# MLP stage: adapters packed per pair of sequences, two pairs of gate/up banks in half 0, side work in single pieces, another order of first loads

### Which function is being tuned?

```python
# B=8 sequences, N=128 tokens, H=512, F=1376, RANK=16, SCALE=0.5
def lora_add(base, inp, A, B):
    Ab = A[layer_idx][lora_indices]          # one adapter per sequence
    Bb = B[layer_idx][lora_indices]
    t = jnp.einsum('bri,bni->bnr', Ab, inp)
    return base + jnp.einsum('bor,bnr->bno', Bb, t) * SCALE
gate = lora_add(jnp.einsum('bnh,fh->bnf', x, W_gate), x, A_gate, B_gate)
up   = lora_add(jnp.einsum('bnh,fh->bnf', x, W_up), x, A_up, B_up)
act  = jax.nn.silu(gate) * up
down = lora_add(jnp.einsum('bnf,hf->bnh', act, W_down), act, A_down, B_down)
x = x + down
# then: x += attention with a paged cache (rotary tables and mask are prepared beside the MLP),
#       x += x @ w_eff.T, w_eff quantised with a codebook (also prepared beside the MLP),
#       x += x @ weight[adapter].T
```

### Which lines change?

The adapter factors are held apart from the weights (`la`, `wb`). The adapter product of a chunk works on two sequences at a time: 2 x 16 ranks, and high, low and high parts stacked on 96 partitions, so that one matmul of 256 columns takes the place of the three parts. Half 0 alternates between two pairs of banks for gate and up. The side work runs in one piece per chunk (`STAGES`), partly on ScalarE. The first loads are one piece of x, the gate half of the first weights, the rest of x, the up half; the adapters come after, all issued by GpSimd for the gate, up and down products, four sequences at a time. The tail chunk uses 96 rows instead of zero padding. Page copies are spread otherwise. Attention and the last two blocks are unchanged, but for page copies in its first units.

```diff
+STACK = 96
+PAIR = 2 * RANK
...
-PARTS = {1: ((1, 2),), 2: ((1, 3), (1, 4)), 3: (), 4: ((2, 0), (2, 1)), 5: ((2, 2), (2, 3)), 6: ((2, 4),), 7: (),
-         8: ((3, 0), (3, 1)), 9: ((3, 2), (3, 3)), 10: ((3, 4),)}
+STAGES = {FC - 1 + i: divmod(i, 3) for i in range(3 * C)}
...
-        gate_ps, up_ps = o_ps[:, :], proj_ps[:, :]
         lad_ps = ring0[:, :]
         seq_ps = [sc0[:, 0, :], sc0[:, 1, :], sc1[:, 0, :], sc1[:, 1, :]]
+        gated_ps = [[o_ps[:, :], proj_ps[:, :]], seq_ps[2:4]]
...
+        def bank_of(n):
+            return n % 2 if n < FC else 0
+        def wait_w(engine, q):
+            engine.wait_ge(S["w_hi"], q + 2)
+            engine.wait_ge(S["w_lo"], q + 2)
...
-            load_w(0)
+            load_x_chunk(0, 0)
+            load(w_raw[:, 0, 0:C * P], ins["WguT"][0, :, 0:C * P], w_first[0])
+            load_x_chunk(0, 1)
+            load_x_chunk(0, 2)
+            load_x_chunk(0, 3)
+            load(w_raw[:, 0, C * P:], ins["WguT"][0, :, C * P:], w_first[1])
             load_w(1)
+            sp.wait_ge(S["idx_in"], 48)
+            for b in range(B):
+                load(wd_raw[:, 0:2, :].rearrange("p a n -> p (a n)")[:, b * 2 * C * RANK:(b + 1) * 2 * C * RANK],
+                     ins["AguT"][bass.ds(adapter(b), 1), :, :].rearrange("a p n -> (a p) n"), S["la_in"])
             load_w(2)
             load_w(3)
-            sp.wait_ge(S["xl_set"], C)
-            load(xT_raw, ins["xT"][:, :, HT:], S["xT_in"])
-            load(x_sb[:, 0:HALF, :], ins["x"][0:HALF].rearrange("b t n -> t b n"), x_in[0])
             for b in range(B):
                 load(lbd[b * RANK:(b + 1) * RANK, :],
                      ins["BdT"][bass.ds(adapter(b), 1), :, :].rearrange("a r f -> (a r) f"), S["lbd_in"])
...
+            for q in range(4, 2 * FC):
                 load_w(q)
...
+                if q == 4:
+                    for c in range(C):
+                        load_x_chunk(1, c)
+                if q == 6:
+                    load(x_sb[:, 0:HALF, :], ins["x"][0:HALF].rearrange("b t n -> t b n"), x_in[0])
                 if 8 <= q < 11:
                     load_wd(q - 8)
...
+                if q == 11:
+                    load_group(0)
+                if q == 12:
+                    load_wd(3)
...
+                if q in (15, 18, 21):
+                    store_group(q // 3 - 5)
+                    load_group(q // 3 - 4)
+                copy_keys(4)
+            for n in range(3):
+                load_wd(CH + n)
...
+            pool.wait_ge(S["idx_in"], 48)
+            def load_adapters(hf):
+                for b in range(hf * HALF, (hf + 1) * HALF):
+                    n = B * NPP + b
+                    a = pool.value_load(idx[0:1, n:n + 1], min_val=0, max_val=15)
+                    pool.dma_start(lb[b * RANK:(b + 1) * RANK, :, :],
+                                   ins["BguT"][bass.ds(a, 1), :, :, :].rearrange("a r k f -> (a r) k f")).then_inc(adapter_in[hf], 16)
+                    pool.dma_start(lad[:, b, 0:FC - 1, :],
+                                   ins["AdT"][bass.ds(a, 1), :, :, :].rearrange("a p c r -> (a p) c r")).then_inc(adapter_in[hf], 16)
+                    pool.dma_start(lad[0:FTAIL, b, FC - 1, :],
+                                   ins["AdTt"][bass.ds(a, 1), :, :].rearrange("a p r -> (a p) r")).then_inc(adapter_in[hf], 16)
+            load_adapters(0)
...
+            for n in range(2, 2 * FC):
+                pool.wait_ge(S["w_hi"], n + 2)
+                copy_values(5)
...
+            def move_leaves(g):
+                act_e.wait_ge(S["leaf_step"], 2 * g + 1)
+                for n in range(4):
+                    i = act_e.activation(prep[:, 4 + n, :], prep[:, 4 + n, :], ACT.Identity, bias=small[:, 2 * n:2 * n + 1])
+                i.then_inc(S["leaf_step"], 1)
...
+            def high_wb(n):
+                hf, m = divmod(n, FC)
+                w = rows(m)
                 if m == 0:
-                    if hf:
-                        act_e.wait_ge(S["gate_up"], 2 * hf * FC)
-                elif m == 1:
-                    act_e.wait_ge(S["t_done"], 2 * hf + 2)
-                else:
-                    act_e.wait_ge(S["gate_up"], 2 * (hf * FC + m - 1))
-                if q == 1:
-                    act_e.wait_ge(S["lb_in"], B * 16)
-                act_e.activation(w_h[:, q % 2, :, 0:C, :], w_blocks(q % 2), ACT.Copy)
-                act_e.activation(w_h[:, q % 2, :, C, :], lb[:, :, m * P:(m + 1) * P], ACT.Copy).then_inc(S["w_hi"], 1)
+                    act_e.wait_ge(adapter_in[hf], 3 * HALF * 16)
+                if n >= 2:
+                    act_e.wait_ge(S["gate_up"], 2 * (n - 1))
+                for j in range(2):
+                    q = 2 * hf + j
+                    src = lb[q * PAIR:(q + 1) * PAIR, :, m * P:m * P + w]
+                    for r in (0, 1) if hf == 0 else (0, 1, q):
+                        i = act_e.activation(wb[r * PAIR:(r + 1) * PAIR, n % 2, j, :, 0:w], src, ACT.Copy)
+                i.then_inc(S["wb_hi"], 1)
...
             def lora_in(hf, k):
-                q = hf * CH
-                if k == 0:
-                    pe.wait_ge(S["w_hi"], q + 1)
-                    pe.wait_ge(S["w_lo"], q + 1)
+                pe.wait_ge(S["la_hi"], k + 1)
+                pe.wait_ge(S["la_lo"], k + 1)
                 if hf and k == 1:
                     pe.wait_ge(S["t_masked"], 4)
                 if hf and k == 0:
-                    pe.wait_ge(S["delta_copied"], 2)
+                    pe.wait_ge(S["delta_copied"], 1)
                 bank = ring[1][:, :] if hf else seq_ps[k]
                 for c in range(C):
-                    if k == 0:
+                    if hf and k == 0:
                         pe.wait_ge(S["xh_set"], C * hf + c + 1)
                         pe.wait_ge(S["xl_set"], C * hf + c + 1)
-                    i = three(bank, [((w_h[:, q % 2, k, c, :], w_l[:, q % 2, k, c, :]), (xT_h[:, c, :], xT_l[:, c, :]))],
-                              c == 0, c == C - 1)
+                    for j in range(2):
+                        ranks = slice((2 * hf + j) * PAIR, (2 * hf + j + 1) * PAIR)
+                        ts = slice(j * 2 * T, (j + 1) * 2 * T)
+                        a_h, a_l = la_h[:, k, c, ranks], la_l[:, k, c, ranks]
+                        for n, (a, x) in enumerate(((a_h, xT_h), (a_h, xT_l), (a_l, xT_h))):
+                            i = mm(bank[0:PAIR, ts], a, x[:, c, ts], start=c == 0 and j == 0 and n == 0, stop=c == C - 1 and j == 1 and n == 2)
                 i.then_inc(S["t_done"], 1)
+            def base(n, k):
+                m = n % FC
+                w = rows(m)
+                bank = gated_ps[bank_of(n)][k]
+                for c in range(C):
+                    if n == 0 and k == 0:
+                        pe.wait_ge(S["xh_set"], c + 1)
+                        pe.wait_ge(S["xl_set"], c + 1)
+                    three(bank[0:w, :], [((w_h[:, n % 2, k, c, 0:w], w_l[:, n % 2, k, c, 0:w]), (xT_h[:, c, :], xT_l[:, c, :]))],
+                          c == 0, False)
             def gate_base(n):
-                hf, m = divmod(n, FC)
-                q = hf * CH + m + 1
-                pe.wait_ge(S["w_hi"], q + 1)
-                pe.wait_ge(S["w_lo"], q + 1)
                 if n:
-                    pe.wait_ge(S["silu"], n)
-                three(gate_ps, [((w_h[:, q % 2, 0, c, :], w_l[:, q % 2, 0, c, :]), (xT_h[:, c, :], xT_l[:, c, :]))
-                                for c in range(C)], True, False)
+                    wait_w(pe, n)
+                    if n >= 2:
+                        pe.wait_ge(S["silu"], n if n >= FC else n - 1)
+                else:
+                    pe.wait_ge(S["w_hi"], 1)
+                    pe.wait_ge(S["w_lo"], 1)
+                base(n, 0)
             def up_base(n):
-                hf, m = divmod(n, FC)
-                q = hf * CH + m + 1
-                if n:
-                    pe.wait_ge(S["act_f"], n)
-                three(up_ps, [((w_h[:, q % 2, 1, c, :], w_l[:, q % 2, 1, c, :]), (xT_h[:, c, :], xT_l[:, c, :]))
-                              for c in range(C)], True, False)
+                if n == 0:
+                    wait_w(pe, 0)
+                if n >= 2:
+                    pe.wait_ge(S["act_f"], n if n >= FC else n - 1)
+                base(n, 1)
             def lora_out(n, k):
                 hf, m = divmod(n, FC)
-                q = hf * CH + m + 1
+                w = rows(m)
+                pe.wait_ge(S["wb_hi"], n + 1)
+                pe.wait_ge(S["wb_lo"], n + 1)
                 if m == 0:
                     pe.wait_ge(S["t_lo"], 3 * hf + k + 1)
-                three((gate_ps, up_ps)[k], [((w_h[:, q % 2, k, C, :], w_l[:, q % 2, k, C, :]), (tb_h[:, k, :], tb_l[:, k, :]))],
-                      False, True).then_inc(S["gate_up"], 1)
+                    pe.wait_ge(S["t_hi"], 2 * (3 * hf + k + 1))
+                for j in range(2):
```

(231 more changed lines are left out.)

312 lines of the change are left out of this document (129 added, 183 removed).

### What does the profiler show before the change?

The page is one execution under the profiler, slowest core; times in us unless marked ns, Lnnn a source line. Parts: engine busy times, 40 slices in busy tenths (PEclk is TensorE's granted clock), DMA queues, the critical chain, the costliest instruction groups (busy, mean ns, idle before and its releaser), DMA issues.

```text
span 1528.9 us, 29324 instructions
## 1 busy us (share of the span) xinstructions
PE 1434.5 (94%) x8014; PEld 1230.2 (80%) x8014; DVE 1163.2 (76%) x2800; ACT 939.4 (61%) x1860; POOL 493.7 (32%) x678
## 2 busy tenths in 40 slices
PE   3998999788999899999999999999999999999988
PEld 2776887667788788888878887888788888888767
DVE  4675767566688788778878886888788778888756
ACT  2333232356677677767767776777677667777643
POOL 4243000155543333333433333343333333433200
PEclk9999999999999999999999999999999999999999
DMA  8678642345321112111111111021112111111214
GB/s 179 207 240 283 197 150 89 98 126 159 111 63 49 50 29 63 60 40 49 50 47 45 57 56 51 29 63 49 51 29 63 60 40 49 50 42 36 97 60 161
DMA packets 104275, 131.03 MB, mean 86 GB/s; under 512 B 11861, under 2 KB 79590, under 8 KB 98838
## 3 DMA queue, kind: packets, MB, share of 16 engines
q1 hardware_dynamic: 98678, 109.49, 23.6%
q0 software_dynamic: 5024, 17.93, 3.9%
q10 hardware_dynamic: 384, 1.41, 0.7%
HBM read 125.63 MB, written 36.72 MB: 106 GB/s over the span
## 4 chain that ended last, share of the span: by engine, by line
PE 75%; issue 9%; DVE 7%; ACT 2%; POOL 2%; DMA 2%; POOLq 1%; SPq 1%; ACTq 0%; DVEq 0%
PE proj_ps L1170 16%; PE sc L1210 12%; PE o_ps L1247 12%; PE proj_ps L1268 11%; PE ring L1229 8%; PE proj_ps L1026 4%; PE o_ps L1026 4%; PE sc L1026 3%; PE ring L1283 2%; PE ring L1295 1%; PE ring L1026 1%; DMA wd_raw<-in_WdT 1%; POOLq L584 1%; DVE w_l L1426 1%; POOL v_pages L585 1%
## 5 line engine op out<-in xcount | busy, mean ns | idle before, releaser
L1699 DVE TENSOR_TENSOR pTl<-ring,pTh 128x512 fp32r<-128x512 f32 x320 | 215.1, 689 | 72.8 <-ACT pTh L851 69.3
L833 ACT ACTIVATE p_sb<-p_sb,bias,rstd 128x640 f32<-128x640 f32 x256 | 235.8, 921 | 46.7 <-DVE bias L1675 46.7
L637 POOL TENSOR_TENSOR rstd<-var,half_neg 128x4 f32<-128x4 f32 x64 | 80.6, 1259 | 532.1 <-DVE var L1736 483.5
L851 ACT ACTIVATE pTh<-ring 128x512 fp32r<-128x512 f32 x320 | 184.4, 599 | 55.2 <-PE ring L1229 54.4
L1665 DVE CUSTOM_DVE_ANT_0 p_sb<-sc,mask 128x640 f32<-128x640 f32 x256 | 209.1, 817 | 4.4 <-PE sc L1210 0.8
L1229 PE MATMUL ring<-ident,p_sb 128*128 128x128 f32 x1280 | 183.5, 274 | 5.7 <-DVE p_sb L1691 3.4
L1170 PE MATMUL proj_ps<-wh,xh 128*128 128x512 f32 (+1 forms) x512 | 179.7, 351 | 8.9 <-issue 8.2
L1229 PEld LDWEIGHTS ring<-ident,p_sb 128*128 128x128 f32 x1280 | 153.9, 141 | 33.5 <-DVE p_sb L1691 3.7
L1170 PE MATMUL proj_ps<-wl,xh 128*128 128x512 f32 (+1 forms) x512 | 172.6, 337 | 0.0
L1170 PE MATMUL proj_ps<-wh,xl 128*128 128x512 f32 (+1 forms) x512 | 172.2, 336 | 0.0
L1210 PE MATMUL sc<-kTh,qTh 128*128 128x320 f32 x512 | 163.5, 319 | 1.8 <-DVE kTl L1800 1.8
(11 more groups left out here) (247 smaller groups left out, 3632.7 us busy)
## 6 DMA issues: line engine op xcount, KB each, us to landing
k_pages<-in_k_cache SPq DMA_DIRECT2D x128, 128.0 KB, 3.4
v_pages<-in_v_cache POOLq DMA_DIRECT2D x128, 128.0 KB, 3.5
k_raw<-k_pages SPq DMA_DIRECT2D x64, 256.0 KB, 3.1
v_raw<-v_pages SPq DMA_DIRECT2D x64, 256.0 KB, 3.0
stage<-in_Wqkv SPq DMA_DIRECT2D x32, 384.0 KB, 3.5
w_raw<-in_WguT SPq DMA_DIRECT2D x20, 512.0 KB, 5.7
stage<-in_WoT SPq DMA_DIRECT2D x32, 256.0 KB, 3.3
w_raw<-in_W3T SPq DMA_DIRECT2D x8, 1024.0 KB, 5.4
```

Source lines behind the costliest of these rows:

```text
L833: act_e.activation(p_sb[:, p_slot(u, h), :], p_sb[:, p_slot(u, h), :], ACT.Exp, bias=bias[:, h:h + 1], scale=rstd[:, u.k % 2, h:h + 1], ac ...
L851: act_e.activation(pTh[:, c, :], ring[c % 2][:, :], ACT.Copy).then_inc(S["pth"], 1)
L1699: v.tensor_tensor(pTl[:, c, :], ring[c % 2][:, :], pTh[:, c, :].bitcast(F32), ALU.subtract).then_inc(S["ptl"], 1)
```

### How fast was the old version?

| | before |
|---|---|
| median of three runs, us | 1533.02 |
| the profiled execution's own time, us | 1530.62 |
| its span, us | 1528.9 |
| TensorE busy (matmul) | 1434.5 us, 94% |
| TensorE weight loads | 1230.2 us, 80% |
| VectorE busy | 1163.2 us, 76% |
| ScalarE busy | 939.4 us, 61% |
| GpSimd busy | 493.7 us, 32% |
| matmul instructions | 8014 |

### Faster or slower?

Run time went down by 1.1%.

The changed kernel takes 1516.82 us (median of 4 runs, 1513.44 to 1522.12) against 1533.6 us before (1532.79 to 1535.52): ratio 0.989, 95% interval 0.987 to 0.9909, 16.8 us less. The profiled execution took 1516.57 us, its span is 1514.8 us.

A forecast was written before the change was run, and what follows sets the result against it. The prediction took TensorE to set the MLP's pace once it runs, after a late start. Its terms: 1533.0 - 18.6 - 12 - 5 - 2 = 1495.4; predicted 1495 us, between 1484 and 1509.

The forecast's parts named there:

- TensorE sets the pace of half 1 once it runs: MLP, half 1: a chunk takes 15, 15 and 12 matmuls back to back, 3.40 + 3.40 + 2.72 us.
- way to the other side: MLP: ScalarE's extra adapter copies pace half 1, GpSimd's adapters come late, nothing saved on the array; 1538 us; slower 0.04.
- Array work: MLP adapter products, both halves: 53,248 fewer columns, 23.6 us, less 5 us for half-width matmuls; 18.6 us saved.
- 5 us were taken back: MLP: allowance against the saved columns for some 316 half-width matmuls of the other adapter products.
- Earlier start: Start of the MLP: first matmul near 10 us instead of 22.6, first adapter results hidden behind three base products; 12 us.
- Half of 11 lost us in half 0: MLP, half 0: second pair of banks and smaller side pieces give back half of 11 us lost inside; 5 us.
- its sum of matmuls: MLP, half 0: 387 matmuls, 87.7 us at 0.227, so it could end at 110 us; output stage starts at 121.56.
- the weights said to have landed 7.06 us late: MLP, half 0: a chunk's weights landing 7.06 us late on the chain, counted among the 11 us lost inside.
- Late loads in the last output stage: MLP, last output stage: fewer late loads, 2 us saved.
- Attention untouched: Attention, after the MLP: untouched by the change, shifts as a whole, with no gain of its own.

### Why was the prediction wrong?

The forecast was 1495 us, 1484 to 1509; measured were 1516.8. The direction was right, the size was not: 16.8 us less instead of 38. In the profiled executions only 8.6 us of the gain are there when the attention begins, and 5.5 us come in the attention, where the forecast had none.

**Main cause.** The step that failed was that TensorE sets the pace of half 1 once it runs, so that every microsecond saved on the array shows. It was read from a stretch of the kernel before in which matmuls followed each other without a gap, 10.2 us a chunk, and not checked for what the change puts beside them. From the gate product of chunk 12 to the last output stage the kernel before took 106.7 us and the changed one 112.9 us, though it has 0.83 us less of matmuls in each of ten chunks and 1.8 us less in the output block between them, and only one more product for the quantised weight's low-rank part (1.05 us). The quantised weight of the third block is prepared beside the chunks, in four groups of three stages. The diff does one stage per chunk from chunk 10 to chunk 21 without a pause; the kernel before had chunks without a stage when the next group was reloaded. So VectorE meets the stage before its data has landed: the loads take 5.4, 4.4 and 7.0 us, and VectorE stands 9.5 us for them in three waits. Since it works in order, the product that the next chunk needs waits behind. Loading the next group one chunk earlier into buffers already free, with all else kept, took 1506.55 us: 10.3 of the 21.8 us that the forecast was off, and 104.4 us instead of 112.9 in that stretch. Leaving the reloads out took 1504.49 us.

**The rest of the side work.** With groups 1 to 3 left out altogether the kernel took 1495.68 us, another 8.8 us less than without the reloads, and the stretch 92.8 us. Three products of the low-rank part are 3.2 us of it. Most of the rest lies in the last two chunks: 24.1 us without the reloads, in which TensorE stands 5.5 us for VectorE and ScalarE, and 17.7 without the groups. In the kernel before these chunks took 22.2 us and, with the same cut, 21.1, so by these executions most of this cost came with the change too. Which piece of side work makes it was not tried; turning one order on ScalarE changed nothing (1515.59 us). The forecast's way to the other side was that ScalarE's extra adapter copies become the pace of half 1. They alone did not: with all of them made and groups 1 to 3 left out, a chunk took 9.37 us.

**Array work, forecast 18.6 us.** Right in kind, and sized too low. 5 us were taken back for half-width matmuls, but six of 256 columns take 0.68 us, exactly as three of 512. Without groups 1 to 3, half 1 from chunk 12 to the last output stage takes 92.8 us in the changed kernel and 102.8 in the one before: 10.0 us, with nothing in the way. An estimate for the whole is 22 chunks at 0.83 us and 16 matmuls fewer in the output stages at 0.227 us, 21.9 us. The Trainium skill, TensorE: Matmul & The Clock Gate, section Back-to-back issue gap, gives N / 2.4 + 2.5 ns for isolated matmuls; worked out from it, an estimate is 109 ns for 256 columns and 216 ns for 512. This trace has 113 ns and 227 ns.

**Earlier start, forecast 12 us.** Mis-sized. The first matmul came 14.8 us earlier, at 7.80 us, but it only ran ahead of the adapters, which were to be hidden behind three base products. These ended at 20.2 us; the first adapter factors, which SyncE loads and not GpSimd, landed at 23.2 us, and TensorE stood 4.5 us for them. At chunk 2 the lead was 10.5 us. Of this 3.6 us are fewer or later matmuls (87 of full width and one product of the quantised weight, 20.8 us, became 48 of full and 56 of half width, 17.2 us); 6.9 us are left for the new order of loads.

**Half of 11 lost us in half 0, forecast 5 us.** Hardly there. The forecast took 11 us as lost inside half 0 and spread over it. Two products of the quantised weight, 2.1 us, were missing from its sum of matmuls, and 7.1 us of the rest lay before chunk 2. After it the kernel before stood for 1.7 us only; the weights said to have landed 7.06 us late were a load 7.06 us long, for which TensorE stood 1.2 us. So a second pair of banks and smaller pieces had little left to give. From chunk 2 to the output stage the time fell by 7.3 us (71.0 to 63.7), with 6.8 us less of matmuls; the changed kernel stood nowhere, but its gate product of chunk 2 took 4.57 us at the lower clock instead of 2.75. Between the halves 3.1 us of the lead were lost again: TensorE stood 7.0 us for VectorE (5.2 in the kernel before) and then ran at the lower clock.

**Late loads in the last output stage, forecast 2 us.** Nothing: 38.6 us before, 38.5 after, although 8 matmuls, 1.8 us, are gone from it.

**Attention untouched.** In the profiled executions it gained 5.5 us (1233.8 to 1228.3 us from its first projection to the end). The page copies are not the reason. The diff leaves 28 value pages instead of 48 for GpSimd to issue between its attention pieces, at 1.1 us each, and TensorE's waits for GpSimd's rotated queries between 300 and 480 us fell. But those for the rotated keys rose; before:

```profile
PE ring L1295 <- POOL q_cos L619: 11.4, 7, 4.6
...
PE ring L1303 <- DVE k_cos L1786: 1.1, 1, 1.1
```

changed:

```profile
PE ring L1390 <- DVE k_cos L1901: 8.8, 3, 4.9
...
PE ring L1382 <- POOL q_cos L620: 0.4, 1, 0.4
```

162 us after its first projection the changed kernel's attention is only 0.4 us ahead, and the last page is issued by then; the other 5 us come later, where both kernels have the same instructions. In the other profiled kernels the attention took 1225.7 to 1233.4 us, in the kernel before without groups 1 to 3 1230.3. So these 5.5 us may be no more than what one execution differs from another; the cause stays open.

### What carries over to other kernels?

When the array gets faster in a stage, ask of each engine beside it how long its own loop takes in one step, loads included: a gapless chain of matmuls says only who was last before the change. Add up the array's products in full, or what is missing from the sum will look like lost time. Side work that reloads its own buffers needs a free step for the landing, or buffers that come free earlier; an in-order engine turns a late side load into a late main result. Count lost time where it lies before crediting a change with it.

### What did the runs show of the hardware?

Half-width matmuls (256 columns) start every 113 ns with a weight load before each, though a weight load is shown with 188 ns, so the loads overlap. In a run of six, halving the width cost nothing (0.68 us for six of 256 as for three of 512); the adapter matmuls in pairs take 0.24 us, against 0.227 us for one of 512.

Standing costs twice, once as time and once as clock. By the windows between 20 and 340 us, the changed kernel ran 41 us at the lower level of 1.2 GHz (the shares 0.83, 0.91, 0.74, 0.91, 0.91, 0.76 and 0.91 of seven windows of 20 us), the kernel before 11 us (0.91, 0.91, 0.93, 0.98). The drop to 0.74 follows a stand of 7.0 us, the one to 0.83 a stand of 4.5 us. At the lower level matmuls of 512 columns start every 0.43 us, at 2.4 GHz every 0.227. The Trainium skill, TensorE: Matmul & The Clock Gate, section What's actually happening, says that the gate passes half or all of the pulses by how busy the array has been; the trace agrees, with starts 0.43 and 0.227 us apart.
